# Third attention's causal masks over 64 rows in two passes, and the two kinds of scores as separate steps

## The chip, the core and the metric

The kernel runs on one core of one Trainium2 chip. The metric is device time in microseconds (us) of one execution. PE is TensorE (matmul), DVE VectorE, ACT ScalarE, POOL GpSimd and SP SyncE. A change of the time of over 1% (27 us here) is told apart from no change.

## The reference

Four transformer layers are applied one after the other to `x` of 16 sequences x 256 positions x 256 features; all attend with 16 heads of 16 features. Layer 0 is a cross attention to a context with a padding mask and an attention mask. Layer 1 is a cross attention and a feed-forward part of 1024. Layer 2 is a causal self attention, a cross attention and a feed-forward part of 256. Layer 3 is a self attention, a cross attention and a feed-forward part of 1024. So there are six attentions, and the third, numbered 2 below, is the only one with a causal mask inside the layer:

```python
energy = jnp.einsum('bhsk,bhtk->bhst', Q, K)
energy = jnp.where(cols[None, None, None, :] >= lengths[:, :, None, None], -jnp.inf, energy)
if causal:
    energy = jnp.where(cols[None, :] > cols[:, None], -jnp.inf, energy)
score = jax.nn.softmax(energy / jnp.sqrt(jnp.asarray(dk, energy.dtype)), axis=-1)
out = jnp.einsum('bhst,bhtk->bhsk', score, V) * m
```

## The kernel before, in words

**Units and steps.** A unit `n` is one attention of one sequence: `n // 16` is the attention `a` (0 to 5), so there are 96 units, and attention a=2 is units 32 to 47. The 16 heads of a unit are taken two at a time, which makes 8 steps `p`. Each step computes scores twice:

- the natural scores, `nat` (queries on partitions, L567 into `ps_nat`), from which DVE takes the row maxima (L1139; L1136 and L1137 in a=2);
- the transposed scores, `st` (keys on partitions, L588 into `ps_st`), seven steps later, when the maxima have been folded into the operands; ACT takes their exponential (L922) into `pt`.

Four steps on, `pvg` multiplies `pt` by the values (L759 into `ps_pv`, 32 matmul records of 128 rows x 32 columns in one group). `ps_nat`, `ps_st` and `ps_pv` are single buffers: the next `nat` waits for the maximum of the last one, the next `st` for the last exponential. Both kinds of scores contract over 64 partitions, and the two of a pair sit on the two halves of the array's rows and start some nanoseconds apart.

**Masks of a=2.** A causal mask is added by matmul: identity (128x128, bf16) times a triangle, accumulated onto the diagonal blocks, four for `nat` (L572) and four for `st` (L593) in each step. The order in a step is st, nat, nat masks, st masks.

**The other work.** Between the steps PE does projections (`pq`, `pk`, `pvv`), transposes of the attention's output (`otr`, L770), of `x` (`xtr`, L808), of the context (`ctr`, L740), and the feed-forward parts (`xff`, `ff1`, `ff2`; L846 is `ff2` of a=3). They share three banks of `ps_misc`, which ACT and DVE empty.

**What sets the order.** `plan()` gives each piece of work a time: 8n plus a number from the tables PRE and POST; `nat` of step p stands at 8n+p, `st` at 8n+p+7, `pvg` at 8n+11 and 8n+15. `Order` sorts them into one list, and each engine walks that list in order and takes what is its own. Between equal times `first` decides: 0 for `nat`, 1 for `st`, 2 for `pvg`, 5 for the rest. `scores()` puts the `st` of a pair ahead of its `nat`.

**Names in a=3.** After the second attention of layer 2, `ff2` goes through DVE L1222 (bias) and L1226 (residual), and the next context's `cn` is masked by DVE L1120, which the transposes `ctr` (L740) wait for; ACT copies those out (L906), and the layer norm's ACT L933 and the exponential come behind it.

Of the kernel before, what the change touches and what calls it, by code (L numbers as in the profile page):

```python
# [7 lines left out]
P = 128  # L8
# [60 lines left out]
def w_pieces(a):  # L69
# [49 lines left out]


def attention(n):

    return n // B


def plan():

    out = []

    def add(at, kind, n, i, first=5):  # L130
        out.append((at, first, len(out), (kind, n, i)))

    add(-11, "pad", 0, 0)
    for k in range(1, TILE_PARTS):
        add(8 * k, "tld", 0, k)
    for n in range(NU):
# [30 lines left out]
class Order:  # L167

    def __init__(self, stages):
# [5 lines left out]
        for e in self.order:  # L175
# [19 lines left out]
            if kind == "ff2":  # L195
                held.pop("ff2", None)
# [1203 lines left out]
```

## Time and profile before

| | |
|---|---|
| Median of 3 runs | 2735.64 us (2723.91, 2735.64, 2744.1) |
| Span of the profiled execution, its only time | 2738.8 us |
| Mean granted TensorE clock | 0.977 of full speed |
| Busy: PE, PEld, DVE, ACT, POOL | 94%, 71%, 67%, 49%, 34% |
| Chain that ended last | PE 80%, DVE 9%, ACT 6% |
| Attention a=1 (from the first maximum to the next attention's) | 520 to 1029 us |
| Attention a=2, a=3 | 1029 to 1437, 1437 to 1848 us |
| Attention a=4, a=5 | 1848 to 2187, 2187 to 2739 us |

PE's busy share is the measure of what is left to gain by waiting less; the stages differ much in it. A row of the trace's list of instructions gives start, duration, engine, line, operation and tiles, how many instructions it groups, and in brackets the idle time before it and what ended that idle time. Matmuls overlap, so what a matmul costs is read from start to start and not from its duration.

### The profile page before, as it was taken

The page shows a single profiled execution, that of the slowest core. Times are in us where ns is not written, and L with a number is a line of the kernel's source. Part 1 is how long each engine was busy: PE and PEld are TensorE (multiplying, and loading weights), DVE is VectorE, ACT ScalarE, POOL GpSimd, SP SyncE. Part 2 cuts the span into 40 slices and gives each one's busy share as a digit, 9 for nine tenths or more (in the row PEclk, how much of TensorE's full clock was granted, in tenths as well). Part 3 has the DMA queues.
Part 4 walks back from the last instruction along what each step waited for, and adds up shares of the span by engine and source line. Part 5 has one row for each costly group of instructions (what it writes and reads, how often), then busy time and mean ns, then how long its engine had stood idle before and what let it go on. Part 6 is the DMA issues. An engine that isn't in the chain of part 4 may idle for free.

```text
span 2738.8 us, 59469 instructions
## 1 busy us (share of the span) xinstructions
PE 2564.0 (94%) x23424; PEld 1944.6 (71%) x23424; DVE 1839.7 (67%) x3835; ACT 1349.9 (49%) x2001; POOL 942.9 (34%) x1158
## 2 busy tenths in 40 slices
PE   7999999989999999988888888989999899999998
PEld 4777777667777778766665665666676668888877
DVE  4666666586666665677767777888878885555552
ACT  0333333344444444444445565666666565555543
POOL 0011111144444443344434565566443342222220
PEclk7999999999999999999999999999999999999999
DMA  3220100122111111122222222222322221111110
GB/s 93 73 74 26 33 26 22 51 72 69 57 57 61 63 57 42 66 86 75 74 82 84 89 76 73 70 74 72 128 87 86 78 84 65 65 67 66 61 61 13
DMA packets 125932, 181.67 MB, mean 66 GB/s; under 512 B 39657, under 2 KB 45977, under 8 KB 125466
## 3 DMA queue, kind: packets, MB, share of 16 engines
q1 hardware_dynamic: 105178, 174.97, 18.5%
q0 software_dynamic: 20480, 2.91, 0.8%
q8 instruction: 189, 3.10, 0.5%
q14 instruction: 85, 0.70, 0.1%
HBM read 40.12 MB, written 4.19 MB: 16 GB/s over the span
## 4 chain that ended last, share of the span: by engine, by line
PE 80%; DVE 9%; ACT 6%; issue 3%; SPq 1%; DMA 1%; POOL 0%; ACTq 0%; DVEq 0%
PE ps_pv L759 11%; PE ps_nat L567 10%; PE ps_st L588 8%; PE ps_misc L855 8%; PE ps_misc L681 5%; PE ps_misc L791 4%; ACT pt L922 4%; PE ps_misc L718 3%; PE ps_misc L824 3%; PE ps_nat L571 3%; PE ps_misc L770 2%; PE ps_misc L826 2%; PE ps_misc L825 2%; DVE mx L1139 2%; PE ps_st L592 2%
## 5 line engine op out<-in xcount | busy, mean ns | idle before, releaser
L922 ACT ACTIVATE pt<-ps_st 128x1024 f32<-128x1024 f32 (+1 forms) x768 | 758.5, 988 | 633.6 <-PE ps_st L592 277.7
L1139 DVE TENSOR_REDUCE mx<-ps_nat 128x4 f32<-128x1024 f32 x640 | 781.8, 1222 | 411.9 <-PE ps_nat L567 283.7
L1260 POOL DMA_DIRECT2D q_st<-shifts_t x640 | 378.9, 598 | 676.4 <-DVE shifts_t L1154 675.6
L588 PE MATMUL ps_st<-q_st,k_st 64*128 64x256 f32 (+1 forms) x2560 | 325.3, 332 | 91.6 <-ACT pt L922 90.2
L759 PE MATMUL ps_pv<-pt,vaug 128*32 128x256 f32 (+1 forms) x6144 | 374.5, 386 | 0.0
L588 PEld LDWEIGHTS ps_st<-q_st,k_st 64*128 64x128 f32 x2560 | 195.2, 187 | 245.6 <-issue 171.3
L1292 POOL TENSOR_TENSOR xn<-xn,tiles 128x512 f32<-128x512 f32 x128 | 163.8, 1280 | 556.7 <-DVE xn L993 313.7
L567 PE MATMUL ps_nat<-k_st,q_st 64*128 64x256 f32 (+1 forms) x2560 | 270.9, 287 | 24.3 <-DVE mx L1139 15.2
L759 PEld LDWEIGHTS ps_pv<-pt,vaug 128*32 128x32 f32 x6144 | 183.9, 113 | 130.2 <-issue 22.1
L1284 POOL TENSOR_TENSOR rstd<-var,half_pow 128x2 f32<-128x2 f32 x144 | 101.6, 709 | 464.4 <-DVE var L989 463.4
L855 PE MATMUL ps_misc<-weights,hT 128*128 128x256 f32 x1024 | 235.5, 381 | 0.0
L567 PEld LDWEIGHTS ps_nat<-k_st,q_st 64*128 64x128 f32 x2560 | 202.6, 189 | 41.3 <-issue 20.1
L855 PEld LDWEIGHTS ps_misc<-weights,hT 128*128 128x128 f32 x1024 | 189.6, 190 | 25.0
L928 ACT ACTIVATE ote<-ps_pv 128x512 f32<-128x512 f32 x192 | 114.8, 598 | 180.3 <-PE ps_pv L759 180.3
L960 ACT ACTIVATE hT<-ps_misc,cols 128x256 f32<-128x256 f32 x288 | 121.0, 471 | 163.0 <-PE ps_misc L826 132.3
L1293 POOL TENSOR_TENSOR xn<-xn,tiles 128x512 f32<-128x512 f32 x128 | 163.9, 1280 | 10.0
L824 PE MATMUL ps_misc<-xF_hi,up_hi 128*128 128x256 f32 x512 | 159.0, 310 | 8.0 <-DVE xF_lo L1063 8.0
L567 PE MATMUL ps_nat<-qk 17*128 17x256 f32 x1024 | 150.6, 412 | 10.1 <-ACT pt L922 6.1
L588 PE MATMUL ps_st<-qk 18*128 18x256 f32 x1024 | 150.3, 409 | 0.0
L825 PE MATMUL ps_misc<-xF_hi,weights_lo 128*128 128x256 f32 x512 | 145.4, 284 | 0.0
L826 PE MATMUL ps_misc<-xF_lo,up_hi 128*128 128x256 f32 x512 | 145.3, 284 | 0.0
L567 PEld LDWEIGHTS ps_nat<-qk 17*128 17x128 f32 x1024 | 91.6, 190 | 55.6 <-issue 34.0
(141 smaller groups left out, 4609.2 us busy)
## 6 DMA issues: line engine op xcount, KB each, us to landing
k_st<-qk SPq DMA_DIRECT2D x480, 128.0 KB, 2.1
q_st<-qk SPq DMA_DIRECT2D x480, 128.0 KB
q_st<-shifts_t POOLq DMA_DIRECT2D x640, 4.0 KB, 1.7
weights<-in_weights SPq DMA_DIRECT2D x19, 512.0 KB, 4.6
cT<-in_ctx_t SPq DMA_DIRECT2D x32, 256.0 KB, 2.8
cn<-in_ctx SPq DMA_DIRECT2D x32, 256.0 KB, 2.8
xT<-in_x_t SPq DMA_DIRECT2D x16, 256.0 KB, 4.1
xn<-in_x SPq DMA_DIRECT2D x16, 256.0 KB, 2.7
```

Source lines behind the costliest of these rows:

```text
L567: return nc.tensor.matmul(ps_nat[:, j, hf, 0:keys], lhs, rhs, start=hf == 0, stop=last)
L588: return nc.tensor.matmul(ps_st[:, j, kh, 0:S - q0], lhs, rhs, start=kh == first, stop=last)
L759: last = nc.tensor.matmul(ps_pv[32 * j:32 * j + 32, c, q0:S], vaug[:, rot, kh, s, :], pt[:, at_p, s % 2, kh * S:(kh + 1) * S - q0], start= ...
L824: nc.tensor.matmul(out, up_hi[dk][:, cut], xF_hi[:, dk, :], start=dk == 0, stop=False)
L825: nc.tensor.matmul(out, lo[:, dk, cut], xF_hi[:, dk, :], start=False, stop=False)
L826: last = nc.tensor.matmul(out, up_hi[dk][:, cut], xF_lo[:, dk, :], start=False, stop=dk == 1)
L855: last = nc.tensor.matmul(bank[:, th * D:(th + 1) * D], hT[:, ch, th * P:(th + 1) * P], wd[:, ch, :], start=part == 0 and ch == 0, stop=pa ...
L922: nc.scalar.activation(pt[:, g % PT_SLOTS, :, 0:used], ps_st[:].rearrange("p j a b -> p j (a b)")[:, :, 0:used], ACT.Exp, scale=SCALE).the ...
L1139: last = nc.vector.reduce_max(out, ps_nat[:], AX)
L1260: nc.gpsimd.dma_start(rows[:, b], shifts_t[32 * b:32 * b + 32, i, :]).then_inc(split_in[rot][i], 16)
L1292: link(nc.gpsimd.tensor_tensor(x, x, tile2("g" + name), ALU.mult))
L1293: nc.gpsimd.tensor_tensor(x, x, tile2("b" + name), ALU.add).then_inc(ln_done, 1)
```

## The change

1. In a=2 the identity becomes `halves_b` and the triangles become two halves each, all over 64 rows. Each mask is added in two passes `r`, and the two heads of a pair take the two row halves, as in the scores: 8 matmuls of 64 rows where there were 4 of 128 rows.
2. `nat` and `st` are separate entries with their own places. `st` stands at 6.99, so it comes first; its masks follow it at once, then come `nat` and its masks. Attention a=0 keeps the old way (`scores0`).
3. Each engine has its own sorted list (`win.by`). On PE a group of two halves (`pvg`, `ff1`, `ff2` and others) may have its second half at a place of its own, here 0.001 behind the first; a piece of other work whose time lies between, or that comes later in the list at the first half's time, stands between the halves. `nat` and `pvg` of a>0 no longer have a `first` of their own: at equal times the list's order decides.
4. DVE's mask of the reciprocals (L1161) is a SCALAR_TENSOR_TENSOR instead of a TENSOR_TENSOR; `pv_done` counts halves; `upper_done` is split in two; the triangles are loaded later, into other buffers, during a=0.

```diff
-        for kind, i, at in PRE[a] + POST[a]:
-            add(8 * n + at, kind, n, i)
+        for kind, i, at, *own in STEPS[a]:
+            add(8 * n + at, kind, n, i, *own)
...
-        for p in range(PAIRS):
-            add(8 * n + p, "nat", n, p, 0)
-            add(8 * n + p + LAG, "st", n, p, 1)
-        for i in range(2):
-            add(8 * n + 4 * i + 3.2, "nmt", n, i)
-            add(8 * n + 4 * i + LAG + 4.4, "pvout", n, i)
-            add(8 * n + 4 * i + LAG + 4, "pvg", n, i, 2)
+        if a == 0:
+            for p in range(PAIRS):
+                add(8 * n + p, "nat", n, p, first=0)
+                add(8 * n + p + LAG, "st", n, p, first=1)
...
+    3: [("ldn", 0, -17.8), ("xtr", 0, -15), ("ctr", 0, -14.3), ("pq", 0, -10.5, {"q": -10.499}), ("pql", 0, -9.45),
...
+        ("lnB", 0, 20.5), ("xff", 0, 23.85), ("ff1", 0, 24.5, {"q": 24.501}), ("ff2", 0, 25, {"q": 25.001}),
+        ("lnA", 1, 26.2), ("lnB", 1, 30.1), ("lnA", 2, 32.4), ("lnB", 2, 33.8), ("nmt", 0, 3.2), ("pvout", 0, 11.4),
+        ("pvg", 0, 11, {"q": 11.001}), ("nmt", 1, 7.2), ("pvout", 1, 15.4), ("pvg", 1, 15, {"q": 15.001}), ("nat", 0, 0),
+        ("st", 0, 6.99), ("nat", 1, 1), ("st", 1, 7.99), ("nat", 2, 2), ("st", 2, 8.99), ("nat", 3, 3), ("st", 3, 9.99),
...
+        for who in "pqadgs":
+            own = [(places[who], first, k, e) for _, first, k, e, places in stages if who in places]
+            self.by[who] = [(e, 1 if who == "q" else 0, at, first, k) for at, first, k, e in sorted(own)]
...
+                def causal_part(out, j, r, later, stop):
+
+                    rows = slice(GROUP * j, GROUP * j + GROUP)
+                    return nc.tensor.matmul(out, halves_b[rows, r, :], later[rows, r, :], start=False, stop=stop)
...
+                def nat_scores(e):
+
+                    need_nat(e)
+                    for hf in range(2):
+                        for j in range(2):
+                            last = nat_part(e, j, hf)
+                    if attention(e[1]) == 2:
+                        for hf in range(2):
+                            for r in range(2):
+                                for j in range(2):
+                                    last = causal_part(ps_nat[:, j, hf, hf * P:(hf + 1) * P], j, r, causal, hf == 1 and r == 1)
+                    last.then_inc(nat_done, 1)
+
+                def st_scores(e):
+
+                    need_st(e)
+                    order = (1, 0) if attention(e[1]) == 2 else (0, 1)
...
-                        for c in range(2):
+                        for c in halves:
                             for kh in range(2):
...
-                        last.then_inc(pv_done, 1)
+                            last.then_inc(pv_done, 1)
...
-                            link(nc.vector.tensor_tensor(rec[:, i], rec[:, i], m, ALU.mult))
+                            link(nc.vector.scalar_tensor_tensor(rec[:, i], rec[:, i], 1.0, m, op0=ALU.mult, op1=ALU.mult))
```

How the rows move is shown at three places. In the rows, the words behind the engine's operation are output, inputs, shape and how many.

Place 1 is PE in a=2, a step with a `pvg`. Before, L588 is st, L567 nat, L572 and L593 are the masks, L759 is `pvg`:

```order
L588 MATMUL ps_st<-q_st,k_st 128x128 x2
L588 MATMUL ps_st<-q_st,k_st 128x256 x2
L567 MATMUL ps_nat<-k_st,q_st 128x128 x2
L567 MATMUL ps_nat<-k_st,q_st 128x256 x2
L572 MATMUL ps_nat<-causal,ident_b 128x128 x4
L593 MATMUL ps_st<-causal_t,ident_b 128x128 x4
L759 MATMUL ps_pv<-pt,vaug 32x256 x4
L759 MATMUL ps_pv<-pt,vaug 32x128 x4
```

The second half of `pvg` follows at once, with two more rows like the last two. In the changed kernel (L636 is st, L615 nat, L641 the masks, L827 `pvg`):

```order
L636 MATMUL ps_st<-q_st,k_st 128x128 x2
L636 MATMUL ps_st<-q_st,k_st 128x256 x2
L641 MATMUL ps_st<-causal_t,halves_b 128x128 x8
L827 MATMUL ps_pv<-pt,vaug 32x256 x4
L827 MATMUL ps_pv<-pt,vaug 32x128 x4
L615 MATMUL ps_nat<-k_st,q_st 128x128 x2
L615 MATMUL ps_nat<-k_st,q_st 128x256 x2
L641 MATMUL ps_nat<-causal,halves_b 128x128 x8
L827 MATMUL ps_pv<-pt,vaug 32x256 x4
L827 MATMUL ps_pv<-pt,vaug 32x128 x4
```

The st masks stand right behind st, and nat with its masks stands between the halves of `pvg`. The same cut is there in a=1, 3, 4 and 5 without masks: 158 of the 160 groups of a=1 to 5 are cut.

Place 2 is PE in a=1, around `otr` (L770, in the changed kernel L838) and `xff` (the second L808, there the second L876). Before:

```order
L588 MATMUL ps_st<-q_st,k_st 128x256 x4
L567 MATMUL ps_nat<-k_st,q_st 128x256 x4
L770 MATMUL ps_misc<-ident,ote 128x128 x4
L718 MATMUL ps_misc<-weights,cT 128x256 x4
L808 MATMUL ps_misc<-ident,xn 128x128 x4
L588 MATMUL ps_st<-q_st,k_st 128x256 x4
L567 MATMUL ps_nat<-k_st,q_st 128x256 x4
L808 MATMUL ps_misc<-ident,xn 128x128 x4
L855 MATMUL ps_misc<-weights,hT 128x256 x8
```

In the changed kernel:

```order
L636 MATMUL ps_st<-q_st,k_st 128x256 x4
L838 MATMUL ps_misc<-ident,ote 128x128 x4
L615 MATMUL ps_nat<-k_st,q_st 128x256 x4
L786 MATMUL ps_misc<-weights,cT 128x256 x4
L876 MATMUL ps_misc<-ident,xn 128x128 x4
L636 MATMUL ps_st<-q_st,k_st 128x256 x4
L876 MATMUL ps_misc<-ident,xn 128x128 x4
L615 MATMUL ps_nat<-k_st,q_st 128x256 x4
L923 MATMUL ps_misc<-weights,hT 128x256 x8
```

`nat` has moved behind the four transposes of equal time: behind `otr` in 14 units of a=1 and 14 of a=5, behind `xff` in 16 units of a=1.

Place 3 is a=3, on two engines. PE before, from the st of a step to `ctr` (L846 is `ff2`, L740 `ctr`):

```order
L588 MATMUL ps_st<-q_st,k_st 128x256 x4
L567 MATMUL ps_nat<-k_st,q_st 128x256 x4
L846 MATMUL ps_misc<-weights,hT 128x256 x4
L808 MATMUL ps_misc<-ident,xn 128x128 x4
L718 MATMUL ps_misc<-weights,cT 128x256 x4
L740 MATMUL ps_misc<-ident,cn 128x128 x4
```

PE in the changed kernel (L914 is `ff2`, L808 now `ctr`):

```order
L636 MATMUL ps_st<-q_st,k_st 128x256 x4
L914 MATMUL ps_misc<-weights,hT 128x256 x2
L615 MATMUL ps_nat<-k_st,q_st 128x256 x4
L876 MATMUL ps_misc<-ident,xn 128x128 x4
L914 MATMUL ps_misc<-weights,hT 128x256 x2
L786 MATMUL ps_misc<-weights,cT 128x256 x4
L808 MATMUL ps_misc<-ident,cn 128x128 x4
```

DVE at the same place, before:

```order
L1157 RECIPROCAL rec<-ps_misc 128x16
L1161 TENSOR_TENSOR rec<-rec,tmask 128x16
L1174 TENSOR_TENSOR on<-ps_misc,rec 128x2x128
L1139 TENSOR_REDUCE mx<-ps_nat 128x2x2
L1222 TENSOR_TENSOR hbuf<-ps_misc,tiles 128x512
L1226 SCALAR_TENSOR_TENSOR xn<-hbuf,tmask,xn 128x256 x2
L1120 TENSOR_SCALAR cn<-cn,tmask 128x256 x2
```

and in the changed kernel:

```order
L1228 RECIPROCAL rec<-ps_misc 128x16
L1232 SCALAR_TENSOR_TENSOR rec<-rec,tmask 128x16
L1245 TENSOR_TENSOR on<-ps_misc,rec 128x2x128
L1293 TENSOR_TENSOR hbuf<-ps_misc,tiles 128x512
L1297 SCALAR_TENSOR_TENSOR xn<-hbuf,tmask,xn 128x256 x2
L1210 TENSOR_REDUCE mx<-ps_nat 128x2x2
L1191 TENSOR_SCALAR cn<-cn,tmask 128x256 x2
```

`ff2` is cut around nat and `xtr`, and DVE takes its two instructions on `ff2` ahead of nat's maximum, in all 16 units; so the mask of the context (L1120, now L1191), for which `ctr` waits, stands behind all three.

## Rows read from the trace of the kernel before

**Rows 1.** Busy us per stretch (a=1 to a=5): PE, PEld, DVE, ACT, POOL; PEclk, DMA share, GB/s.

```profile
520.00:1029.00 509.00, 493.53 (x3967) 382.48 (x3966) 336.41 (x661) 232.90 (x367) 206.96 (x243) 0.98 0.18 62
1029.00:1437.00 408.00, 371.73 (x4227) 294.89 (x4226) 279.79 (x741) 186.72 (x282) 159.17 (x201) 0.99 0.21 71
1437.00:1848.00 411.00, 361.53 (x3110) 254.94 (x3109) 323.22 (x758) 247.07 (x363) 231.82 (x270) 0.95 0.23 78
1848.00:2187.00 339.00, 309.94 (x3034) 232.93 (x3033) 275.80 (x520) 214.49 (x297) 149.70 (x198) 0.98 0.27 91
2187.00:2739.00 552.00, 532.03 (x4295) 426.51 (x4293) 304.54 (x595) 304.15 (x500) 131.05 (x188) 0.99 0.17 60
```

**Rows 2.** Waits of PE in a=2: us in total, times, longest us.

```profile
PE ps_st L588 <- ACT pt L922: 26.4, 35, 1.0
```

**Rows 3.** Instructions of PE around one pvg of a=4, in narrow windows.

```profile
2003.40 0.28 PE L567 MATMUL ps_nat<-k_st,q_st 64*128 64x256 f32 x2
2003.61 0.41 PE L759 MATMUL ps_pv<-pt,vaug 128*32 128x256 f32 x2
...
2005.14 0.40 PE L759 MATMUL ps_pv<-pt,vaug 128*32 128x256 f32 x4
2005.47 0.39 PE L588 MATMUL ps_st<-q_st,k_st 64*128 64x256 f32 x2
...
2005.69 0.28 PE L588 MATMUL ps_st<-q_st,k_st 64*128 64x256 f32 x2
2005.81 0.28 PE L567 MATMUL ps_nat<-k_st,q_st 64*128 64x256 f32 x2
```

**Rows 4.** A step of a=2 with nothing between: PE, then ACT.

```profile
1254.60 0.50 PE L588 MATMUL ps_st<-q_st,k_st 64*128 64x128 f32 x4
1255.25 0.40 PE L572 MATMUL ps_nat<-causal,ident_b 128*128 128x128 bf16 x4
1255.49 0.39 PE L593 MATMUL ps_st<-causal_t,ident_b 128*128 128x128 bf16 x4
1256.77 0.50 PE L588 MATMUL ps_st<-q_st,k_st 64*128 64x128 f32 x4 [0.90 <-ACT pt L922]
...
1255.91 0.81 ACT L922 ACTIVATE pt<-ps_st 128x768 f32<-128x768 f32 x1 [0.56 <-PE ps_st L593]
```

**Rows 5.** One unit of a=3, PE around `ff2` and `ctr`.

```profile
1668.77 0.50 PE L588 MATMUL ps_st<-q_st,k_st 64*128 64x256 f32 x4
1669.43 1.99 PE L846 MATMUL ps_misc<-weights,hT 128*128 128x256 f32 x8
1671.26 0.60 PE L808 MATMUL ps_misc<-ident,xn 128*128 128x128 f32 x4
1671.70 1.89 PE L718 MATMUL ps_misc<-weights,cT 128*128 128x256 f32 x8
1673.65 0.66 PE L740 MATMUL ps_misc<-ident,cn 128*128 128x128 f32 x4
...
1676.97 0.50 PE L588 MATMUL ps_st<-q_st,k_st 64*128 64x256 f32 x4 [1.99 <-ACT pt L922]
```

**Rows 6.** The same unit on DVE.

```profile
1669.85 1.21 DVE L1139 TENSOR_REDUCE mx<-ps_nat 128x4 f32<-128x1024 f32 x1
1671.46 0.69 DVE L1222 TENSOR_TENSOR hbuf<-ps_misc,tiles 128x512 f32<-128x512 f32 x1 [0.40 <-PE ps_misc L846]
...
1672.99 0.61 DVE L1120 TENSOR_SCALAR cn<-cn,tmask 128x256 f32<-128x256 f32 x2
```

**Rows 7.** The turn of a unit in a=4: PE, then DVE.

```profile
2018.26 0.50 PE L567 MATMUL ps_nat<-k_st,q_st 64*128 64x256 f32 x4
...
2013.86 1.22 DVE L1139 TENSOR_REDUCE mx<-ps_nat 128x4 f32<-128x1024 f32 x1 [0.91 <-PE ps_nat L567]
2016.98 1.22 DVE L1139 TENSOR_REDUCE mx<-ps_nat 128x4 f32<-128x1024 f32 x1
```

**Rows 8.** DVE's mask of the reciprocals: ns min/median/max.

```profile
L1161 DVE TENSOR_TENSOR rec<-rec,tmask x64: 174/176/1966, 1086.3 to 1873.2; 128x16 f32<-128x16 f32 x64
```

More of the change, by code:

```diff
@@ L123, in attention, with add @@
     return n // B
+USERS = {"pad": "sd", "hlv": "sd", "tld": "s", "wsp": "d", "wld": "s", "ldx": "s", "ldt": "s", "ldn": "s", "pen": "s", "nat": "pd", "st": "pa",
+         "nmt": "dgs", "pvout": "a", "pvg": "p", "pq": "pad", "pk": "pad", "pql": "d", "pkl": "d", "kin": "s", "qin": "s",
+         "q0b": "d", "e0": "p", "len": "d", "pvv": "pad", "pvt": "pa", "ctr": "dpa", "xtr": "pa", "xtl": "d", "xff": "pa",
+         "xfl": "d", "otr": "pd", "ott": "pad", "opr": "pd", "lnA": "dg", "lnB": "dag", "clnA": "dg", "clnB": "d", "pb": "g",
+         "res": "g", "msk": "d", "ff1": "pa", "ff2a": "p", "ff2": "pd", "store": "s"}
 def plan():
     out = []
-    def add(at, kind, n, i, first=5):
-        out.append((at, first, len(out), (kind, n, i)))
+    def add(at, kind, n, i, own="", first=5):
+        places = {who: round(at, 4) for who in USERS[kind]}
+        for who, shift in own.items() if own else ():
+            places[who] = round(8 * n + shift, 4)
+        out.append((round(at, 4), first, len(out), (kind, n, i), places))
     add(-11, "pad", 0, 0)
+    add(20, "hlv", 0, 0, {"s": 12})
     for k in range(1, TILE_PARTS):
@@ new lines, in st_scores @@
+                def st_scores(e):
+                    need_st(e)
+                    order = (1, 0) if attention(e[1]) == 2 else (0, 1)
+                    for kh in order:
+                        for j in range(2):
+                            last = st_part(e, j, kh)
+                    if attention(e[1]) == 2:
+                        for kh in order:
+                            for r in range(2):
+                                for j in range(2):
+                                    last = causal_part(ps_st[:, j, kh, 0:P], j, r, causal_t, kh == 0 and r == 1)
+                    last.then_inc(st_done, 1)
@@ L633, in _ @@
+                for at, (e, part) in enumerate(win.by["p"]):
                     kind, n, i = e
@@ L678, in _ @@
                             wv = w("qk"[qk] + str(a), D)
-                            for j in range(2):
+                            for j in halves:
                                 for dk in range(2):
@@ L785, in _ @@
                             wait_out(pe, ("ott", n, 0))
-                        bank = open_bank(e)
+                        bank = open_bank(e, part)
                         wo = w("o" + str(a), D)
-                        for th in range(2):
+                        for th in halves:
                             for c in range(2):
@@ L843, in _ @@
                             wait_out(pe, ("ff1", n, 0))
-                            for th in range(2):
+                            for th in halves:
                                 for ch in range(2):
@@ L1037, in _ @@
                         qk = "pq pk".split().index(e[0])
-                        dve.wait_ge(upper_done, 1 + sum(win.before(e, like, lambda m, j: attention(m) > 0) for like in ("pq", "pk")))
+                        dve.wait_ge(upper_done[e[0]], nth(e, lambda m, j: attention(m) > 0))
                         if a == 1:
```

299 lines of the change are left out of this document (159 added, 140 removed), and 7 rows, old and new, of the table STEPS.

## The prediction

> **What bounds the kernel now.** I first read the busy times by stretch, one for each attention [rows 1]. PE is busy 493.5 of 509 us in a=1 and 532.0 of 552 in a=5: there nearly every us that PE gets in addition is a us of time. In a=2, a=3 and a=4 it is busy 371.7 of 408, 361.5 of 411 and 309.9 of 339, so it is idle for 36, 49 and 29 us: there a change pays or costs through waits. Next come the waits of PE in a=2: 26.4 us in 35 waits of st for the exponential [rows 2], the most that an earlier exponential can give back there. Then the instructions of PE around one pvg, read from start to start [rows 3], for what a change of tile size costs. Last the steps where the change moves something that is waited for: a bare step of a=2 [rows 4], a unit of a=3 on PE and DVE [rows 5, 6], the turn of a unit of a=4 [rows 7].
>
> The sum is made against the profiled execution, 2738.8 us; the median of the runs is 2735.64, so that execution is 3 us above it and the sum is carried over as a difference.
>
> **What a switch of tile size costs.** The scores are 64-row pairs, pvg is 128 rows by 32 columns. Pair follows pair after 0.12 us (2005.69 to 2005.81); the last nat pair before pvg takes 0.21 (2003.40 to 2003.61), 0.09 more. pvg runs in 8 passes of 0.22 (2003.61 to 2005.14 is seven of them); from its last pass to st it is 0.33 (2005.14 to 2005.47), 0.11 more. And the first st pair behind it takes 0.22 (2005.47 to 2005.69), 0.10 more. One excursion from scores to another size and back costs 0.30 us [rows 3].
>
> **The cut of pvg.** The order on PE shows that the equal times now put nat between the halves of pvg, in 158 of 160 groups of a=1 to a=5. Before it was st, nat, pvg: one excursion. Now it is st, half, nat, half: two. So each cut costs 0.30 us of PE. In a=1 nat also moves behind the transposes of otr (14 units) and of xff (16): they too have 128 rows, and what was st, nat, transposes, projection becomes st, transposes, nat, projection, one excursion more, which I price the same. That makes in a=1 32 + 30 = 62 excursions, 18.6 us, of which I put **+18** on the path, since PE idles for 3% there. In a=5 it is 32 + 14 = 46, 13.8 us: **+13**. The bounds are half of this, if PE's small idle time were all in the right places, and 1.5 times this, if otr, without nat in front of it, waits for ACT's copy.
>
> **a=2: masks and order.** In the bare step [rows 4] st starts at 1254.60, the nat masks at 1255.25, the st masks at 1255.49, the exponential at 1255.91; the next st waits for it until 1256.77, and 0.90 of that is waiting. Four masks take 0.24 us (1255.25 to 1255.49), 0.06 each. In the changed order the st masks stand behind the two pairs of st, 0.22 + 0.12 = 0.34 after its start instead of 0.89: the exponential can start 0.55 us earlier. What is late next is DVE: nat and its masks now end some 0.2 us later in the step than before, and the next nat waits for the maximum; so a bare step falls from 2.17 to about 1.7 rather than to 1.62. 35 waits [rows 2] times 0.55 are 19 us; some are shorter than that, so I take **-16**, with 0 and -26.4 as ends. In PE's own work nothing is gained: the masks' switches go, the cuts' come, and the number of changes of tile size in a=2 stays (294 before, 293 now, counted in the order).
>
> The price of eight masks over 64 rows is not in the trace. If the two of a pair run side by side as the pairs of scores do (two records at one start, the next pair 0.12 later [rows 3]), four pairs take the 0.24 that four masks of 128 rows take now. If each runs alone it is 0.48, and 256 times 0.24, 61 us, come in addition. I take the first, because 64-row operands on the two row halves are just what the scores have; the second is a rival below. The Trainium skill, page "TensorE: Matmul & The Clock Gate", section "Back-to-back issue gap", gives about 81 ns for each pair of weight load and matmul at 128 columns in a real kernel, which speaks against eight masks for four. This trace has 60 ns for its masks [rows 4], and the measurement decides; by the page's figure, as an estimate, eight would take 0.65 us and the masks would add 256 x 0.41 = 105 us, and the sum would end at 2899.
>
> **a=3: ff2, nat and the context's mask.** [rows 5, 6] Before, ff2 ran in one piece from 1669.43 to 1671.26, 0.92 a half; DVE took nat's maximum at 1669.85 meanwhile, then L1222 at 1671.46 and L1226, and the context's mask L1120 at 1672.99, which ended as PE came to ctr (L740) at 1673.65. Now: st at 1668.77, its two pairs 0.22 + 0.21, half of ff2 0.92, back to scores 0.11, nat's pairs 0.43, xtr 0.44 (1671.26 to 1671.70), the second half 0.92: ff2 ends at 1672.02, 0.76 later. L1222 starts at 1672.22; L1222 and L1226 take 1.53 (1671.46 to 1672.99); only now comes the maximum, 1.21, then L1120, 0.61: it ends at 1675.57. ctr starts 1.9 us later than it did. Queued behind ctr on PE are st and nat of two steps; and the longest wait of the unit, 1.99 us at 1676.97, is for an exponential that stands on ACT behind the copy of ctr, so it moves with ctr and doesn't absorb it. The moved order holds in all 16 units; I count 12, as at the ends of the stage and where the context's mask was already late (the order is the same, the times aren't) less is lost: 23 us. The 32 cuts are 9.6 us, of which I take half, 5, since a part lies in front of waits that stay. **+28**, with ends 0 (all in the 49 us idle) and 16 x 1.9 + 9.6 = 40. PE's longer idle times could bring more time at the lower of the clock's two levels; the granted clock is 0.95 in this stretch [rows 1] against 0.98 and 0.99 in the others, and I leave that in the upper end.
>
> **a=4: the last maximum of a unit.** [rows 7] At the turn of a unit nat stood in front of pvg; DVE waited 0.91 for it, took its maximum at 2013.86 and worked without a gap to the end of the maximum that starts at 2016.98; nat at 2018.26 started right behind that. Now nat stands behind half of pvg: 0.43 for st, 3 x 0.22 + 0.33 for the half, 1.42 after st instead of 0.34, and its first pair is slower by 0.10. DVE's whole row comes 1.2 us later, and so does the nat at its end. I count 11 of 16 units, 13 us, and half of the other 16 cuts, 2: **+15**, with ends 0 and 24.
>
> **The rest.** DVE's mask of the reciprocals (64 times) changes its form. Its median, 176 ns, is next to its minimum of 174 [rows 8], so most have nothing to lose; DVE is busy for 69% of a=2 and 79% of a=3 and its idle time there hides even a us on each: 0. The orders of ACT and POOL are the same; SP loads the triangles during a=0 instead of at the start, behind nothing that is waited for, and DVE makes them in three more instructions under PE's work of a=0: 0. That the first half of pvg waits for fewer exponentials gains nothing, since the st in front of it already waited for the exponential of the step before.
>
> **Sum.** 18 + 13 - 16 + 28 + 15 = +58 us: 2735.6 + 58 = **2794 us** at the median, 2797 for an execution like the profiled one.
>
> **Rivals.** (A) *The idle time takes it.* The cuts and late maxima of a=3 and a=4 fall into the 49 + 29 us in which PE waits anyway. For it: the idle time is enough. Against: in [rows 5] and [rows 7] the wait hangs on just the work that comes later. Then it is 18 + 13 - 16 = +15: 2751. (B) *The other side: not slower.* Place: the switch behind pvg. If the 0.11 and 0.10 are not due to the size but to weights that have to be loaded anyway, and nat's load slips under the second half of pvg, a cut costs under 0.1; and if the exponential's head start removes all waits of a=2, the sum is -26 with some 10 for the 108 excursions of a=1 and a=5, and a=3 and a=4 as in (A): 2720. It decides from a cut of 0.1 us down. Against it: the same 0.22 for the first pair stands where nothing but the size in front differs. (C) *The masks run one by one.* +61 on PE in a=2, of which 36 us of idle time take perhaps half: 2794 + 45 = 2839.
>
> **Chances and range.** The forecast 0.62, (A) 0.20, (B) 0.08, (C) 0.10. Within 1%, 27 us, a measurement of this kernel tells nothing: that is (A), most of (B) and the lower edge of the forecast, 0.26. Faster by more is the rest of (B) with a=2 better than its end, 0.05. Slower by more 0.69. The low end of the range, 2745, lies just under (A); the high end, 2840, takes in the upper ends of a=1, a=3 and a=4 together, 1.5 x 18 + 40 + 24 beside 13 - 16 (+88, 2824), and (C).
>
> **What would show it.** In the list of instructions: a nat between two halves of pvg, its first pair 0.22 before its second; in a=3 a wait of ctr for L1191 (the old L1120) of over a us, in most units, which before was next to none; in a=4 a nat that waits for the maximum after the turn. By stretch: a=1 and a=5 longer with PE just as busy, a=2 shorter, a=3 with the largest growth. Eight masks in 0.24 us or 0.48 settle (C). The forecast is wrong if a=1 doesn't grow by over 9 us, or if ctr doesn't wait in a=3.

## The result and the profile after

The changed kernel takes 2828.11 us (median of 4 runs, 2825.33 to 2832.46) against 2733.19 us before: 1.0344 times as long, 95% interval 1.0312 to 1.0377, 95 us slower. Its profiled execution has a span of 2828.6 us. The forecast was 2794, range 2745 to 2840: the direction and the range held, and the sum, +58, was 37 us short of +95.

The busy times by stretch answer to [rows 1]; the columns are the same, the stretches run again from the first maximum of one attention to that of the next:

```profile
510.00:1032.00 522.00, 506.37 (x3974) 380.84 (x3971) 330.21 (x663) 233.86 (x368) 207.72 (x244) 1.00 0.18 61
1032.00:1430.00 398.00, 381.89 (x5220) 297.19 (x5220) 272.45 (x743) 185.68 (x281) 158.46 (x201) 1.00 0.22 74
1430.00:1891.00 461.00, 394.71 (x3128) 258.26 (x3124) 320.08 (x752) 246.52 (x362) 230.76 (x269) 0.91 0.20 68
1891.00:2258.00 367.00, 331.37 (x3038) 237.64 (x3037) 273.30 (x522) 215.12 (x298) 150.29 (x198) 0.97 0.25 84
2258.00:2829.00 571.00, 551.43 (x4293) 426.40 (x4292) 304.73 (x594) 304.09 (x500) 130.65 (x188) 0.99 0.17 58
```

a=1 is longer by 13 us and a=5 by 19, each with PE as busy as before; a=2 is shorter by 10, a=3 longer by 50 and a=4 by 28. a=3 stands out by its granted clock, 0.91 after 0.95. The stretches are cut at different places of the work where nat has moved, so the account below goes by units: from the first exponential of a unit to that of a later one.

| Piece of the profiled execution | before | after | change | forecast |
|---|---|---|---|---|
| Begin to unit 1 | 90.0 | 79.5 | -10.5 | 0 |
| Units 1 to 18: a=0 and the turn to a=1 | 512.0 | 501.8 | -10.2 | 0 |
| Units 18 to 32, a=1 | 457.3 | 480.2 | +22.9 | +18 |
| Units 32 to 48, a=2 | 396.1 | 386.5 | -9.6 | -16 |
| Units 48 to 64, a=3 | 412.1 | 466.3 | +54.1 | +28 |
| Units 64 to 80, a=4 | 336.4 | 360.7 | +24.3 | +15 |
| Units 80 to 95 and the end, a=5 | 534.9 | 553.6 | +18.7 | +13 |

**The cut.** A step of a=1 on PE, with a cut pvg (the counterpart of [rows 3]):

```profile
800.37 0.50 PE L636 MATMUL ps_st<-q_st,k_st 64*128 64x256 f32 x4
800.81 1.07 PE L827 MATMUL ps_pv<-pt,vaug 128*32 128x256 f32 x16
801.81 0.50 PE L615 MATMUL ps_nat<-k_st,q_st 64*128 64x256 f32 x4
802.24 1.07 PE L827 MATMUL ps_pv<-pt,vaug 128*32 128x256 f32 x16
803.24 0.39 PE L892 MATMUL ps_misc<-xF_hi,up_hi 128*128 128x256 f32 x1
```

Scores 0.44, half a pvg 1.00, scores 0.43, half a pvg 1.00: 2.87 us from st to the next work. By [rows 3] the uncut step takes 0.22 + 0.12 + 0.12 + 0.21 for st and nat and 1.86 for pvg, 2.53. This cut costs 0.34 us.

**a=2.** A bare step on PE, and its exponential on ACT, answering to [rows 4]:

```profile
1255.63 0.50 PE L636 MATMUL ps_st<-q_st,k_st 64*128 64x128 f32 x4
1255.96 0.40 PE L641 MATMUL ps_st<-causal_t,halves_b 64*128 64x128 bf16 x8
1256.17 0.48 PE L615 MATMUL ps_nat<-k_st,q_st 64*128 64x128 f32 x4
1256.49 0.40 PE L641 MATMUL ps_nat<-causal,halves_b 64*128 64x128 bf16 x8
1257.27 0.50 PE L636 MATMUL ps_st<-q_st,k_st 64*128 64x128 f32 x4 [0.38 <-ACT pt L990]
...
1256.40 0.81 ACT L990 ACTIVATE pt<-ps_st 128x768 f32<-128x768 f32 x1
```

Eight masks take 0.21 us (1255.96 to 1256.17), where four took 0.24: the pairs run side by side. A pair follows a pair after 0.06 us, as one mask of 128 rows followed the other; the 0.03 us between the two sums lie behind the last mask, where nat starts sooner than the next masks did. The exponential starts 0.77 us after st instead of 1.31, and the step takes 1.64 instead of 2.17. In all of a=2 PE waits 8.0 us for the exponential in 19 waits, instead of the 26.4 us in 35 of [rows 2].

**a=3.** One unit, PE and then DVE, answering to [rows 5] and [rows 6]:

```profile
1688.68 0.50 PE L636 MATMUL ps_st<-q_st,k_st 64*128 64x256 f32 x4
1689.33 1.10 PE L914 MATMUL ps_misc<-weights,hT 128*128 128x256 f32 x4 [0.15 <-ACT hT L1028]
1691.29 1.03 PE L914 MATMUL ps_misc<-weights,hT 128*128 128x256 f32 x4
1695.68 0.66 PE L808 MATMUL ps_misc<-ident,cn 128*128 128x128 f32 x4 [1.63 <-DVE cn L1191]
1699.00 0.80 PE L636 MATMUL ps_st<-q_st,k_st 64*128 64x256 f32 x4 [2.00 <-ACT pt L990]
...
1692.36 0.69 DVE L1293 TENSOR_TENSOR hbuf<-ps_misc,tiles 128x512 f32<-128x512 f32 x1 [2.65 <-PE ps_misc L914]
1693.88 1.22 DVE L1210 TENSOR_REDUCE mx<-ps_nat 128x4 f32<-128x1024 f32 x1
1695.02 0.61 DVE L1191 TENSOR_SCALAR cn<-cn,tmask 128x256 f32<-128x256 f32 x2
```

ctr starts 7.00 us after st; before it was 4.88. DVE stands still for 2.65 us until ff2 is whole, then works through ff2, the maximum and the mask, and PE waits 1.63 us for the mask. The 2.00 us wait for the exponential is still there behind it. Two waits of PE in a=3 (us in total, times, longest): the one for the mask, L1191, comes 13 times, 18.7 us in all; before there were 2 such waits, 1.3 us.

```profile
PE ps_st L636 <- ACT pt L990: 38.5, 31, 2.0
PE ps_misc L808 <- DVE cn L1191: 18.7, 13, 1.6
```

During the second of these waits the granted clock falls to half, the lower of its two levels. Three stretches of the same unit, columns as in the busy times above:

```profile
1690.90:1697.70 6.80, 4.47 (x28) 3.44 (x28) 5.03 (x13) 2.52 (x5) 0.21 (x1) 1.00 0.00 0
1697.70:1704.50 6.80, 5.50 (x42) 2.54 (x44) 3.44 (x10) 2.37 (x4) 3.86 (x4) 0.51 0.34 122
1704.50:1711.30 6.80, 5.92 (x43) 4.65 (x42) 4.17 (x8) 5.35 (x8) 4.93 (x6) 0.99 0.15 44
```

In the kernel before, the unit of [rows 5] had one stretch of 3.5 us of it:

```profile
1677.90:1681.40 3.50, 3.50 (x36) 1.74 (x30) 1.65 (x4) 1.06 (x2) 3.41 (x6) 0.52 0.53 195
```

Over all of a=3 (from its first exponential to that of a=4) the lower level lasts 89 us instead of 37.

**a=4.** The turn of a unit, PE and DVE, answering to [rows 7]:

```profile
2052.93 0.50 PE L615 MATMUL ps_nat<-k_st,q_st 64*128 64x256 f32 x4
2057.61 0.50 PE L615 MATMUL ps_nat<-k_st,q_st 64*128 64x256 f32 x4 [0.54 <-DVE mx L1210]
...
2053.47 1.22 DVE L1210 TENSOR_REDUCE mx<-ps_nat 128x4 f32<-128x1024 f32 x1 [2.11 <-PE ps_nat L615]
2056.34 1.22 DVE L1210 TENSOR_REDUCE mx<-ps_nat 128x4 f32<-128x1024 f32 x1
```

DVE waits 2.11 us for nat, 1.20 more than before, and the nat at the end of its row waits 0.54 for it.

**a=5.** The same lateness shows behind the second cut of a unit, PE and then DVE:

```profile
2551.25 0.50 PE L636 MATMUL ps_st<-q_st,k_st 64*128 64x256 f32 x4
2551.73 0.50 PE L615 MATMUL ps_nat<-k_st,q_st 64*128 64x256 f32 x4
...
2550.36 1.23 DVE L1210 TENSOR_REDUCE mx<-ps_nat 128x4 f32<-128x1024 f32 x1 [1.69 <-PE ps_nat L615]
```

The maximum ends at 2551.59 and nat starts 0.14 us behind it, 0.48 after its st. In the kernel before, the maximum of this step starts at 2466.91 and nat at 2469.01, long behind its end and 0.34 after its st.

### The profile page after: what moved, and what is told of

Read it like the earlier page. It is cut to its first block, busy times and chain, and to the rows that moved or that the text cites. A ratio compares the mean times of both kernels' runs of the same rounds, so it can differ in the third digit from the quotient of the medians.

```text
span 2828.6 us, 61476 instructions
## 1 busy us (share of the span) xinstructions
PE 2647.9 (94%) x24405; PEld 1947.3 (69%) x24448; DVE 1820.9 (64%) x3836; ACT 1350.0 (48%) x2001; POOL 942.1 (33%) x1158
## 4 chain that ended last, share of the span: by engine, by line
PE 81%; DVE 8%; ACT 6%; issue 4%; SPq 1%; DMA 1%; POOL 0%; ACTq 0%; DVEq 0%
PE ps_pv L827 12%; PE ps_nat L615 11%; PE ps_misc L923 8%; PE ps_st L636 8%; PE ps_misc L749 6%; PE ps_misc L859 4%; DVE mx L1210 3%; PE ps_misc L786 3%; ACT pt L990 3%; PE ps_misc L892 3%; PE ps_nat L618 2%; PE ps_misc L838 2%; PE ps_misc L894 2%; PE ps_misc L893 2%; PE ps_misc L734 2%
## 5 line engine op out<-in xcount | busy, mean ns | idle before, releaser
L827 PE MATMUL ps_pv<-pt,vaug 128*32 128x256 f32 (+1 forms) x6144 | 415.4, 394 | 0.0
L636 PE MATMUL ps_st<-q_st,k_st 64*128 64x256 f32 (+1 forms) x2560 | 328.8, 335 | 70.9 <-ACT pt L990 69.6
L636 PEld LDWEIGHTS ps_st<-q_st,k_st 64*128 64x128 f32 x2560 | 198.3, 190 | 225.8 <-issue 164.0
L615 PE MATMUL ps_nat<-k_st,q_st 64*128 64x256 f32 (+1 forms) x2560 | 301.7, 314 | 22.6 <-DVE mx L1210 17.9
L615 PEld LDWEIGHTS ps_nat<-k_st,q_st 64*128 64x128 f32 x2560 | 199.4, 190 | 120.3 <-issue 88.2
L827 PEld LDWEIGHTS ps_pv<-pt,vaug 128*32 128x32 f32 x6144 | 168.6, 113 | 130.4 <-issue 26.5
L615 PE MATMUL ps_nat<-qk 17*128 17x256 f32 x1024 | 145.8, 401 | 10.5 <-ACT pt L990 6.1
L636 PE MATMUL ps_st<-qk 18*128 18x256 f32 x1024 | 144.9, 400 | 1.0 <-ACT pt L990 1.0
L838 PE MATMUL ps_misc<-ident,ote 128*128 128x128 f32 x768 | 122.7, 283 | 7.8 <-ACT ote L996 7.8
## 6 DMA issues: line engine op xcount, KB each, us to landing
weights<-in_weights SPq DMA_DIRECT2D x19, 512.0 KB, 4.6
```

The costliest lines, as they stand in the source:

```text
L615: return nc.tensor.matmul(ps_nat[:, j, hf, 0:keys], lhs, rhs, start=hf == 0, stop=last)
L636: return nc.tensor.matmul(ps_st[:, j, kh, 0:S - q0], lhs, rhs, start=kh == first, stop=last)
L827: last = nc.tensor.matmul(ps_pv[32 * j:32 * j + 32, c, q0:S], vaug[:, rot, kh, s, :], pt[:, at_p, s % 2, kh * S:(kh + 1) * S - q0], start= ...
L838: last = nc.tensor.transpose(bank[:, c * P:(c + 1) * P], ote[:, i, g, hf * P:(hf + 1) * P], ident[:])
```

## The experiments

Theory 1 says that the equal times cost it, by switches of tile size, by DVE's work that comes late, and by the clock behind longer waits, and that the masks over 64 rows gain. Its rival differs from run to run. The table has the mean time of a unit, in us, from the first exponentials of units 18 to 32, 34 to 46, 50 to 62, 66 to 78 and 82 to 94. These means come from one profiled execution of each kernel; the medians come from all runs, and each ratio is to the kernel before, run beside it:

| Kernel | a=1 | a=2 | a=3 | a=4 | a=5 | median | ratio to before (95%) |
|---|---|---|---|---|---|---|---|
| before | 32.67 | 23.60 | 26.40 | 20.25 | 32.58 | 2733.19 | |
| changed | 34.30 | 22.31 | 30.51 | 21.83 | 33.97 | 2828.11 | 1.0344 (1.0312 to 1.0377) |
| e1 nat first | 32.64 | 22.23 | 26.84 | 20.25 | 32.58 | 2718.46 | 0.9955 (0.994 to 0.997) |
| e2 no cut | 33.64 | 22.48 | 29.11 | 20.14 | 33.02 | 2770.19 | 1.0144 (1.0123 to 1.0165) |
| e3 ff2 back | 34.30 | 22.37 | 27.94 | 21.92 | 33.95 | 2796.08 | 1.0239 (1.0217 to 1.0262) |
| e4 otr back | 33.27 | 22.35 | 30.04 | 21.87 | 33.50 | 2810.31 | 1.0289 (1.0264 to 1.0314) |
| e5 ctr early | 34.30 | 22.34 | 27.44 | 21.86 | 33.97 | 2797.91 | 1.0253 (1.023 to 1.0275) |
| e6 nat behind | 34.08 | 23.70 | 33.91 | 24.47 | 34.64 | 2957.59 | 1.083 (1.0802 to 1.0858) |
| e7 wide masks | 32.64 | 23.73 | 26.86 | 20.25 | 32.59 | 2741.47 | 1.0042 (1.0019 to 1.0064) |
| e8 old mask order | 32.67 | 23.09 | 26.85 | 20.25 | 32.58 | 2723.1 | 0.9981 (0.9966 to 0.9997) |
| e9 before, form of DVE's mask | 32.67 | 23.58 | 26.26 | 20.25 | 32.58 | 2733.37 | 0.999 (0.997 to 1.0009) |
| e10 nat first, ctr early | 32.63 | 22.07 | 26.42 | 20.25 | 32.59 | 2711.35 | 0.9897 (0.9863 to 0.9932) |
| e11 start load | 32.61 | 22.19 | 26.84 | 20.25 | 32.59 | 2712.85 | 0.9926 (0.9904 to 0.9949) |

### e1: nat ahead at all equal times

```diff
-            add(8 * n + at, kind, n, i, *own)
+            add(8 * n + at, kind, n, i, *own, first=0 if kind == "nat" else 5)
```

> The changed kernel, with nat ahead of other work of equal time again (first=0), in all attentions: no pvg is cut, otr, xff and ff2 stand behind nat as before; the masks over 64 rows behind st stay. Theory 1 (the equal times cost all of it): a=1, 3, 4 and 5 take as long as before the change, a=2 gains the measured 1.07 us a unit and two cuts of 0.30, 27 us in all, and the 20 us by which the changed kernel was ahead at the third unit of a=1 stay: about 2690. Theory 2 (the masks of 64 rows and the separate steps cost it, the equal times little): 2810 to 2830.

2718.46 us. Theory 2 is refuted: one rule for equal times takes back 110 us and leaves the masks and the separate steps. a=1, a=4 and a=5 are as before to 0.03 us a unit; a=3 keeps 0.44. The 2690 of theory 1 was wrong by 28: it had added 27 us for a=2 (15 came from unit 32 to 48) and 20 us of lead, which was read against a profiled execution of 2738.8, above the median. The profiled execution of this kernel (2709.12) is in turn the fastest of its ten, so its table row flatters it by some us.

### e2: nat ahead of pvg alone

```diff
+            add(8 * n + at, kind, n, i, *own, first=0 if kind == "nat" and (i in (3, 7)) else 5)
```

> The changed kernel with nat ahead of pvg alone (steps 3 and 7), so that no pvg is cut; otr, xff and ff2 keep their new places. Theory 1 (0.30 us for a switch out of scores and back, and in a=4 a late maximum): 64 cuts in a=1 and a=5 give back 19 us, a=4 its 24 us (1.41 a unit), a=3 some 10, a=2 some 5 to 10: about 2765. Theory 2 (a cut is nearly free, its switches being weights that are loaded anyway, and only the late maximum of a=4 counts): a=4 alone, about 2810.

2770.19: theory 1. The cuts cost 58 us. A unit of a=1 gives back 0.66, two cuts of 0.33. The others give back more than that: a=4 1.69 and a=5 0.95, where a cut also makes the maximum late, and a=3 1.40, where the lower clock falls from 89 to 68 us as well.

### e3: nat ahead of ff2 alone, in a=3

```diff
+            add(8 * n + at, kind, n, i, *own, first=0 if kind == "nat" and (i == 1 and 51 <= n <= 66) else 5)
```

> The changed kernel with nat of step 1 ahead of ff2 alone, in the units of a=3: ff2 in one piece behind nat, and on DVE its two instructions behind nat's maximum. pvg stays cut. Theory 1 (the context's mask late behind them, 1.9 us a unit, and the clock's lower level for 6.8 us instead of 3.4 in each unit because PE then stands still twice, some 1.5 us): a=3 loses 3 to 3.5 us less a unit, about 2780, and the stretches at the lower clock are 3.4 us again. Theory 2 (the cuts and PE's own work make a=3 longer, the wait of ctr only takes the place of the wait for the exponential): 16 switches, 5 us, about 2823.

2796.08: 32 us back, 2.57 a unit of a=3, nearer to theory 1 than to the 5 us of theory 2. PE's wait for the mask falls from 1.63 to 0.50 us a unit. The lower clock in a=3 falls from 89 to 44 us; three of its stretches there are still 6.8 us, so "3.4 us again" held for most units and not for all.

### e4: nat ahead of otr and xff, in a=1 and a=5

```diff
+            add(8 * n + at, kind, n, i, *own, first=0 if kind == "nat" and (i == 0 and (18 <= n <= 33 or n >= 82) or i == 1 and 19 <= n <= 34) else 5)
```

> The changed kernel with nat ahead of otr and xff again in a=1 and a=5 alone; pvg stays cut. Theory 1 (each nat behind four transposes is a switch more, 0.30 us, and in a=1 otr waits uncovered for ACT's copy, some 0.3): a=1 gives back 1.73 - 0.60 = 1.1 us a unit, 17 us, a=5 1.33 - 0.60 = 0.7, 10 us: about 2801. Theory 2 (transposes and projections have one size, so nat's place among them is free, and the cuts alone make a=1 and a=5 longer): 2822 to 2828.

2810.31: 18 us back, 1.03 a unit of a=1 and 0.47 of a=5. Theory 1 had 1.1 and 0.7; theory 2 is out. PE's wait of otr for ACT's copy in a=1 is 3.8 us in this kernel and 7.2 in the changed one: this is part of what the price of a switch didn't hold in a=1. e2, e3 and e4 together give back 58 + 32 + 18 = 108, e1 gave 110. By the ratios, each to the kernel before beside it, it is 55 + 29 + 15 = 99 against 106; each of these is known to some 10 us, and within that the three causes add up.

### e5: the context's mask earlier on DVE

```diff
-    3: [("ldn", 0, -17.8), ("xtr", 0, -15), ("ctr", 0, -14.3), ("pq", 0, -10.5, {"q": -10.499}), ("pql", 0, -9.45),
+    3: [("ldn", 0, -17.8), ("xtr", 0, -15), ("ctr", 0, -14.3, {"d": -15.1}), ("pq", 0, -10.5, {"q": -10.499}), ("pql", 0, -9.45),
```

> The changed kernel with one thing moved: in a=3 DVE masks the context ahead of its two instructions on ff2 and of nat's maximum instead of behind them. PE's order is that of the change, cuts and ff2 included. Theory 1 (ctr's wait for that mask is what the new place of ff2 costs, with the lower clock that follows): a unit of a=3 falls from 30.5 us to about 28, the wait of ctr is gone, about 2797. Theory 2 (ff2's halves on PE and the late maximum cost it, and the wait of ctr only shows it): at most the 18.7 us that PE waits for it in a=3 are moved to other waits, 2820 to 2828.

2797.91: theory 1. PE's order is untouched, ff2 cut as it was, and a unit of a=3 falls by 3.07 us. PE's wait for the mask in a=3 of this kernel:

```profile
PE ps_misc L808 <- DVE cn L1191: 0.2, 1, 0.2
```

And the busy times and the clock of that stretch:

```profile
1430.00:1850.00 420.00, 372.06 (x3062) 250.31 (x3060) 331.00 (x746) 242.82 (x357) 226.88 (x265) 0.97 0.22 74
```

The 18.7 us of waiting are gone and the clock is back at 0.97. Of the 3.07 us, 1.4 are the wait (18.7 us over 13 units). The rest goes with the clock: the lower level falls from 89 to 34 us, and if work takes twice as long there, 55 us less of it are up to 27 us. No run moves the clock without the wait.

### e6: nat behind the whole pvg

```diff
-        ("pvg", 0, 11, {"q": 11.001}), ("nmt", 1, 7.2), ("pvout", 1, 15.4), ("pvg", 1, 15, {"q": 15.001}), ("nat", 0, 0),
+        ("pvg", 0, 11, {"q": 11}), ("nmt", 1, 7.2), ("pvout", 1, 15.4), ("pvg", 1, 15, {"q": 15}), ("nat", 0, 0),
```

> The changed kernel with both halves of pvg at one time, so that nat stands behind the whole of pvg: no cut, but nat a half pvg later still. Theory 1 (a cut costs by its two more switches and nat's lateness costs by DVE's chain): where other 128-row work or st follows, one or two switches less, some 0.1 to 0.3 us for 64 groups, 10 to 15 us off in a=1 and a=5; in a=4 the last maximum another 1.0 us later, some 0.7 to 1.0 us more a unit; together about 2820. Theory 2 (only the switches count): a=4 falls too, about 2790.

2957.59: neither theory gave this. It refutes theory 2 (fewer switches, 129 us slower) and shows that theory 1 had nat's lateness far too small: a=4 takes 2.6 us a unit more, not 0.7 to 1.0, and a=3 3.4. Part of that is the clock again: the lower level lasts 126 us in a=3 (89 in the changed kernel) and 51 in a=4 (20). PE's wait for the maximum in a=4 (1990 to 2380 us of this kernel):

```profile
PE ps_nat L615 <- DVE mx L1210: 47.1, 47, 1.5
```

With `ps_nat` single, the nat of the next step waits for a maximum that starts only behind pvg: after each of the two groups the delay meets PE again (1.54 and 1.18 us in most units), where the changed kernel has one wait of 0.54 a unit.

### e7 and e8: size of the masks, and their place

e7 has 128 rows in one pass in the new place, e8 64 rows in the old place; both have nat ahead.

```diff
-                    rows = slice(GROUP * j, GROUP * j + GROUP)
+                    rows = slice(0, P)
...
-                            for r in range(2):
+                            for r in range(1):
...
-        return np.tile(m.reshape(2, GROUP, P).transpose(1, 0, 2).reshape(GROUP, 2 * P), (2, 1))
+        return np.concatenate([m, np.zeros((P, P), np.float32)], 1)
```

> The kernel with nat ahead at equal times, but with the causal masks of a=2 as four matmuls of 128 rows again, each four directly behind its scores (st, its masks, nat, its masks). Theory 1 (the size of the masks matters through the switches): two excursions a step more, 0.6 us, of which waits take a part: a unit of a=2 2 to 4 us longer than with masks of 64 rows, 2750 to 2780. Theory 2 (only the place of the masks matters, so the 64 rows are worth nothing): as with masks of 64 rows, 2718.

```diff
                     elif kind == "nat":
                         nat_scores(e)
+                        before = win.by["p"][at - 1][0]
+                        if before[0] == "st" and attention(before[1]) == 2:
+                            st_masks(before)
```

> The kernel with nat ahead at equal times and masks over 64 rows, but in the old order: st, nat, nat masks, st masks. Theory 1 (what a=2 gains comes from the exponential's earlier start, 0.47 us): most of the 1.36 us a unit is lost, a unit of a=2 23.2 to 23.6 us, about 2735. Theory 2 (the gain comes from the switches that fall away with the 64 rows): a unit stays at 22.2 to 22.5, about 2720.

A unit of a=2 takes 23.60 us with 128 rows in the old place, 23.73 with 128 rows in the new one, 23.09 with 64 rows in the old one, 22.23 with both. The new place alone is worth nothing, the 64 rows alone 0.51, both 1.37. PE's waits for the exponential in a=2 tell the two apart: 26.4 us before, 25.3 in e8, 2.3 in e7 and 9.4 in e1. So the place takes the waits away, with masks of either size, and the size decides whether PE has to pay for it. e7 goes by theory 1 in kind (1.50 us a unit against e1), but its 2 to 4 us and 2750 were too high: 2741. e8 lies between its theories: 0.86 lost. The steps of e7 show how PE pays: with 128 rows a mask between st and nat is an excursion.

```profile
1251.40 0.50 PE L636 MATMUL ps_st<-q_st,k_st 64*128 64x128 f32 x4
1251.84 0.40 PE L641 MATMUL ps_st<-causal_t,halves_b 128*128 128x128 bf16 x4
1252.16 0.50 PE L615 MATMUL ps_nat<-k_st,q_st 64*128 64x128 f32 x4
1252.59 0.40 PE L641 MATMUL ps_nat<-causal,halves_b 128*128 128x128 bf16 x4
```

nat starts 0.76 us after st here and 0.54 in the changed kernel (1255.63 to 1256.17 above); the head start of the exponential is paid back on PE.

### e9: the form of DVE's mask alone, in the kernel before

```diff
-                            link(nc.vector.tensor_tensor(rec[:, i], rec[:, i], m, ALU.mult))
+                            link(nc.vector.scalar_tensor_tensor(rec[:, i], rec[:, i], 1.0, m, op0=ALU.mult, op1=ALU.mult))
```

> The kernel before the change with the mask of the reciprocals as SCALAR_TENSOR_TENSOR, nothing else. Theory 1 (this edit is worth nothing; and the 10 us by which the changed kernels reach the second unit earlier belong to the start of the profiled execution, not to the change): within 5 us of the kernel before, and the first exponential between 51 and 54 us as in the changed kernels. Theory 2 (the start is faster by the change, because the triangles are no longer loaded there): the first exponential again near 59 us. If the edit counts, the units of a=2 and a=3 get shorter by some 0.5 us, 15 us in all.

2733.37, no difference: costing this edit at nothing was right. But the first exponential came at 59.0 us, as in the kernel before, where the ten profiled executions with the change so far have 50.7 to 54.2: the early start goes with the change, as theory 2 has it. Its reason, the load of the triangles, is what e11 tries.

### e10: both

The edits of e1 and e5 together.

> The kernel with nat ahead at equal times and, in a=3, the context masked by DVE ahead of its work on ff2, as a version that may beat both. Theory 1 (with ff2 behind nat's maximum the mask ends just as PE comes to ctr, so it has little to give): 0 to 0.4 us a unit in a=3, 2712 to 2718. Theory 2 (ctr still sets the unit's longest wait through the exponential behind it): over 1 us a unit, about 2700.

2711.35, a unit of a=3 0.42 us shorter than in e1: theory 1, just past its edge. This version beats both kernels; its ratio to the kernel before is 0.9897.

### e11: a load at the start again

The kernel of e1 with a load of the old size at the old place and its two DVE instructions:

```diff
+                sp.dma_start(xn[:, B - 3, 0, 0:2 * P], t["halves"][:, 0:2 * P]).then_inc(raw_masks, 16)
...
-                dve.wait_ge(raw_masks, 32)
+                dve.wait_ge(raw_masks, 48)
...
+                for c, dst in enumerate((causal, causal_t)):
+                    nc.vector.tensor_scalar(dst[:, 0], xn[:, B - 3, 0, c * P:(c + 1) * P], NEG, None, ALU.mult).then_inc(const_made, 1)
```

> The kernel with nat ahead at equal times, with a load of the old triangles' size (128 x 256) at the start again, where the kernel before had its load, and the two DVE instructions on it, which PE's first nat waits for; their result isn't used. Theory 1 (the load at the start costs the 10 us by which all changed kernels reach their second unit earlier, through a longer stretch at the lower clock): the first exponential near 59 us again instead of 51 to 54, the lower clock for some 27 us in one piece from about 40 us on, and a time 7 to 11 us longer, about 2728. Theory 2 (the start differs for another reason): the first exponential at 51 to 54 us, 2718.

2712.85, first exponential at 51.2 us: theory 1 is refuted, the load isn't the cause. What differs is the granted clock from 39 to 66 us. The kernel before:

```profile
39.60:66.90 27.30, 25.68 (x110) 16.67 (x110) 8.33 (x11) 4.53 (x5) 0.00 (x0) 0.50 0.18 34
```

The changed kernel:

```profile
38.90:66.00 27.10, 24.56 (x194) 17.30 (x198) 14.57 (x17) 7.01 (x8) 0.00 (x0) 0.87 0.37 84
```

And e11:

```profile
38.90:66.00 27.10, 24.57 (x204) 17.29 (x207) 15.13 (x19) 7.60 (x8) 0.00 (x0) 0.89 0.38 89
```

The kernel before works at the lower level for the whole stretch, the kernels with the change for 7 to 20 us. Why they leave it earlier stays open.

## Why the prediction was right, and where its sum was short

**The switch.** 0.30 us for an excursion was forecast; the cut costs 0.34 in the rows and 0.33 by e2. The Trainium skill, page "TensorEngine Tiling (Array Packing)", section "Key Properties", says that changing the tiling mode drains TensorE. The trace agrees that such a change costs time, 0.34 us there and back; that it is a drain no run here shows. a=1 was forecast at +18 and grew by 22.9: the term of otr was mis-sized, its 0.30 left out the wait for ACT's copy (3.4 us by e4), which the upper bound named. a=5 came to +18.7 for +13: the late maximum, priced for a=4 alone, meets PE there too, so that the two cuts of a unit cost 0.95 by e2 and not 0.60.

**a=2.** -9.6 against -16. The mechanism was as told (exponential 0.54 earlier, bare step 1.64 for about 1.7), and e7 and e8 add that the head start pays only because the masks have the size of the scores. Without cuts a unit gains 1.37 us, with them 1.29; in units 36 to 44, where no lower clock falls in any of the three kernels, it is 1.35 and 1.07. Mis-sized were the first units: 32 to 34 grew by 3.4 us while the work of a=1, cut and switched more often, still ran among them.

**a=3.** The chain of the forecast is in the rows, term by term: ff2 whole, L1293 and L1297, the maximum, the mask; 2.1 us later for 1.9 forecast. Its size was off by 26 us: +54.1 for +28, past the upper end of 40. The clock, left in the upper end, is the term that failed. PE now stands still twice within 5 us, and the lower level lasts 6.8 us in most units instead of 3.4; 51 us more at half speed are, as an estimate, up to 25 us. e5 shows that it hangs on the wait for the mask. The factor of 12 units was low too: 13 units waited.

**a=4.** +24.3 for +15, at its upper end. DVE's row is 1.20 us late, as worked out, and in the units of the middle where the clock is the same (67, 69, 70, 72 to 74, 76) each grows by 1.4, for 1.2 and half a cut forecast. The rest is in two places that the sum had at nothing: units 64 and 65, where the work of a=3 still runs, grow by 2.3 each, and the lower clock lasts 20 us in a=4 instead of 10.

**Not seen.** 21 us of gain ahead of unit 18, the third of a=1. At the turn from a=0 to a=1 the kernel before did the two passes of nat (64 rows) and of st (18 rows) alternately; a step there, before:

```profile
523.16 0.39 PE L567 MATMUL ps_nat<-k_st,q_st 64*128 64x256 f32 x2
523.47 0.70 PE L588 MATMUL ps_st<-qk 18*128 18x256 f32 x4
524.10 0.39 PE L567 MATMUL ps_nat<-k_st,q_st 64*128 64x256 f32 x2
524.42 0.70 PE L588 MATMUL ps_st<-qk 18*128 18x256 f32 x4
525.05 0.61 PE L592 MATMUL ps_st<-on,ident_b 128*128 128x256 bf16 x4
525.50 0.60 PE L770 MATMUL ps_misc<-ident,ote 128*128 128x128 f32 x4
```

and after:

```profile
508.10 1.13 PE L636 MATMUL ps_st<-qk 18*128 18x256 f32 x8
509.17 0.61 PE L621 MATMUL ps_st<-on,ident_b 128*128 128x256 bf16 x4
509.71 0.50 PE L615 MATMUL ps_nat<-k_st,q_st 64*128 64x256 f32 x4
510.14 1.99 PE L786 MATMUL ps_misc<-weights,cT 128*128 128x256 f32 x8
```

2.34 us have become 2.04, in 8 steps 2.4 us, and the first exponential of unit 16 gains 6.7 on that of unit 15, where the kernel before had 10 us at the lower clock. Separate steps thus gained something that the forecast, which looked for them in a=2 alone, costed at nothing; how much of the 6.7 is the clock isn't shown. Another 3.3 us come in unit 17, where 7 us at the lower clock are gone, but not in e1, which has the separate steps too. The other 10 us are the start, whose cause e11 leaves open.

**The range.** That the time lies inside it is partly luck. From unit 18 to the end the kernel grew by 110 us, where the sum has 58; only the 21 us of gain ahead of that, which the prediction costed at nothing, brought it back to 90 in the profiled execution. Without them the median would lie near 2849, above the range.

**The rivals.** (A), idle time takes it: refuted, a=3 and a=4 grew by 78 us with 78 us idle. (B), a cut under 0.1 us: refuted by the 0.34. (C), masks one by one: refuted by 0.21 us for eight. The 81 ns for a pair of weight load and matmul of the Trainium skill's page "TensorE: Matmul & The Clock Gate", section "Back-to-back issue gap", which would have made the sum 2899, are not borne out here: eight matmuls in 0.21 us are 26 ns each.

## What to carry to other kernels

When a plan by times is rewritten, the order at equal times is part of the plan: here it was worth about 110 us, while the rest of the change gained 12 to 15 (e1). Keep small work of one tile size together; a group that is cut for something of another size costs there and back. And price a longer wait on TensorE with what follows it: here two waits close together cost about as much again in clock.

## What was not expected of the hardware

A wait of 1.63 us ahead of one of 2.00, with 1.3 us of work between, went with a stretch at the lower clock of 6.8 us, where the second wait alone had 3.4; with the first wait taken away (e5) all but the last of the stretches in a=3 were 3.4 us again. Eight mask matmuls of 64 rows, in pairs on the two row halves, take no longer (0.21 us) than four of 128 rows (0.24), for the same sum; the prediction assumed this, and no earlier row had shown it for masks.
